# Three stages per layer in one stream: the joins between them rewritten

## The edit

The layer loop is written out in Python, so that layers are constants, and the barriers between stages go (one is left, ahead of the last cross-attention). In place of the barriers there are semaphore waits on what the stage before did with the same buffer. Each engine's tail slots of one stage are woven with the first slots of the next. The FFN's output moves from PSUM bank po to pv[0], and its last residual is added in the next layer's first slot. For layers 1 to 3, the first of the four low chunks is split in the FFN's last batch, as is the high part of the second; GpSimd splits the fourth chunk in slot 5 (in layers 1 to 3, slots 4 and 5) where it was slot 6, behind the slot's first division by the softmax sums where it was ahead of it, and the chunks' columns are rearranged. The waits below are examples; there are about twenty such `elif`/`else` branches.

```diff
-QK_AT = [4 * CH, 6 * CH, 7 * CH, 2 * CH]
-V_AT = [5 * CH, 5 * CH + 512, 3 * CH, 3 * CH + 512]
-LOW_ORDER = [0, 3, 2, 1]
+QK_AT = [4 * CH, 6 * CH, 7 * CH, 3 * CH]
+V_AT = [5 * CH, 5 * CH + 512, 2 * CH, 2 * CH + 512]
+LOW_ORDER = [0, 2, 3, 1]
+LOW_HI = ({0: (0, 1), 1: (2, 3), 2: (4, 5), 4: (6, 7)}, {1: (4,), 2: (5,), 3: (6,), 4: (7,)})
+LOW_LO = ({1: (0, 1), 2: (2, 3), 3: (4, 5), 5: (6, 7)}, {0: (2, 3), 2: (4,), 3: (5,), 4: (6,), 5: (7,)})
-        LOW_SLOT = {0: (0, 1), 1: (2, 3), 3: (4, 5), 5: (6, 7)}
...
         def a_slot_pe(pe, a, s, mode, b0=None):
...
                 if old(1):
                     pe.wait_ge(a_ex, N(1, 1))
+                elif a.l:
+                    pe.wait_ge(c_gl, a.past)
...
+            if b0:
+                b_scores_pe(pe, b0, 0, "first")
+                b_qk_pe(pe, 1, b0.uses + 1, b0.lns + 1, 0)
             if at(1):
                 turn(1)
                 out_of(1, 0)
...
+            if b0:
+                pe.wait_ge(ctx_b, b0.contexts + 1)
+                b_v_pe(pe, 0, b0.vuses + B_V_OF[0])
             if at(1):
                 out_of(1, 1)
...
         def a_slot_pool(pool, a, s, mode, b, l):
-            if mode == "first" and s - 1 in LOW_SLOT:
-                for i in LOW_SLOT[s - 1]:
-                    low_lo(pool, l, i)
             if new:
                 over_sum(0)
+                if mode == "first":
+                    for i in LOW_LO[l > 0].get(s, ()):
+                        low_lo(pool, l, i)
...
         def c_slot_act(act, a, m, mode):
+            if mode == "last" and a.l + 1 < L and m in (5, 6):
+                low_hi(act, a.l + 1, m - 5)
...
         def c_slot_pool(pool, a, m, mode, b):
+            if mode == "last" and a.l + 1 < L and m >= 6:
+                low_lo(pool, a.l + 1, m - 6)
...
-        def run(eng, stage, l, bar, pre, slot, slots, tails):
+        def batches(eng, stage, l, slot, begin=0):
             a = at(0)
-            pre(a)
-            for i in range(slots):
+            for i in range(begin, 8):
                 slot(a, i, "first", 0)
...
-            a = at(B)
-            for i in range(tails):
-                slot(a, i, "tail", B)
-            barrier(eng, bar)
...
-        def layers(eng, body):
-            with eng.Fori(0, L) as l:
-                body(l)
...
         def _(pe):
-            def body(l):
+            for l in range(L):
+                need = {2: 1, 3: 2, 5: 3, 6: 4}
                 def a_slot(a, s, mode, b):
-                    if mode == "first":
-                        need = {1: 3, 2: NA_HIGH + 1, 3: NA_HIGH + 2, 5: NA_HIGH + 3, 6: NA_HIGH + 4}
-                        if s in need:
-                            pe.wait_ge(w_lo, l * PER_LAYER + need[s])
+                    if mode == "first" and s == 1 and l == 0:
+                        pe.wait_ge(w_lo, 3)
+                    if mode == "first" and s in need:
+                        pe.wait_ge(w_lo, l * PER_LAYER + NA_HIGH + need[s])
                     a_slot_pe(pe, a, s, mode)
-                run(pe, 0, l, 3 * l + 1, lambda a: None, a_slot, NPAIR, 2)
-                run(pe, 1, l, 3 * l + 2, lambda a: None, lambda a, p, mode, b: b_slot_pe(pe, a, p, mode, b), NPAIR, 5)
-                run(pe, 2, l, 3 * l + 3, lambda a: None,
-                    lambda a, m, mode, b: c_slot_pe(pe, a, m, mode), 8, 3)
-            layers(pe, body)
+                batches(pe, 0, l, a_slot)
+                a, b0 = At(pe, l, B, 0), At(pe, l, 0, 1)
+                a_slot_pe(pe, a, 0, "tail", b0)
+                b_slot_pe(pe, b0, 1, "first", 0)
+                a_slot_pe(pe, a, 1, "tail")
+                batches(pe, 1, l, lambda a, p, mode, b: b_slot_pe(pe, a, p, mode, b), 2)
+                a, c0 = At(pe, l, B, 1), At(pe, l, 0, 2)
+                pe.wait_ge(w_lo, (l + 1) * PER_LAYER + NA_HIGH)
+                for m in range(5):
+                    c_slot_pe(pe, c0, m, "first", a)
+                batches(pe, 2, l, lambda a, m, mode, b: c_slot_pe(pe, a, m, mode), 5)
+                a = At(pe, l, B, 2)
+                c_slot_pe(pe, a, 0, "tail")
+                c_slot_pe(pe, a, 1, "tail")
+                if l + 1 < L:
+                    a_qk_pe(pe, 0, a.uses + 1, a.lns + 1)
+                c_slot_pe(pe, a, 2, "tail")
+                if l + 1 < L:
+                    a_v_pe(pe, A_V[7], a.vuses, a.lns + 1)
+            barrier(pe, 1)
             final_pe(pe)
```

More of the change, by code:

```diff
@@ L257, in __init__ @@
                 self.b, self.l = b, l
+                self.past = l * QK_USES
+                self.own = self.past + QK_USES
                 self.t = keep(l * B + b)
@@ L522, in a_slot_pe @@
                     pe.wait_ge(a_xr, a.t)
+                elif p == 0 and a.l:
+                    pe.wait_ge(b_xr, a.l * B)
                 for q in range(2):
@@ L553, in exp @@
                     act.wait_ge(a_tp, N(1, j))
+                elif a.l:
+                    act.wait_ge(c_gw, a.past)
                 for q in range(2):
@@ L562, in a_slot_act @@
                 exp(0)
+            if b0:
+                b_exp_act(act, b0, 0, "first")
             if mode == "first" and s == 2:
@@ L585, in a_slot_act, with a_slot_dve @@
                 a_v_act(act, A_V[s], a.vuses + A_VNTH[s])
+            if b0:
+                act.wait_ge(a_pv, a.heads - 4)
+                b_v_act(act, 0, b0.vuses + B_V_OF[0])
             if at(1):
                 halves_meet(1, 1)
-            if mode == "first" and s in LOW_SLOT:
-                for i in LOW_SLOT[s]:
+            if mode == "first":
+                for i in LOW_HI[a.l > 0].get(s, ()):
                     low_hi(act, a.l, i)
-        def a_slot_dve(dve, a, s, mode, b):
+        def a_slot_dve(dve, a, s, mode, b, b0=None):
             new, old = mode != "tail", (lambda k: s - k >= 0 or mode != "first")
@@ L614, in add @@
                     dve.wait_ge(a_ol, a.pairs + (s - k) - 1)
+                elif j == 0 and a.l:
+                    dve.wait_ge(b_ol, a.past)
                 r = slice(D * j, D * j + D)
@@ L626, in a_slot_dve @@
                 top(1)
+            if s == 0 and mode == "first" and a.l:
+                residual(dve, c_f2, a.past, c_xr, B - 1, a.l * 24, pv[0])
             if new:
@@ L630, in a_slot_dve @@
                 residual(dve, a_op, a.pairs, a_xr, b - 1, a.biases)
-            if mode == "first" and s == 1:
+            if mode == "first" and s == 1 and a.l == 0:
                 dve.wait_ge(x_rest, 16)
@@ L649, in a_slot_dve, with residual @@
                 add(1, 1)
[L650 to L654, removed]
+        def residual(dve, full, count, done, b, xbs, bank=po):
             dve.wait_ge(full, count)
             dve.wait_ge(xb, xbs)
-            dve.tensor_tensor(xs(b), po[:, :].rearrange("p (q c) -> p q c", q=2), xs(b), ALU.add)\
+            dve.tensor_tensor(xs(b), bank[:, :].rearrange("p (q c) -> p q c", q=2), xs(b), ALU.add)\
                 .then_inc(done, 1)
@@ L785, in b_slot_pe @@
                     pe.wait_ge(b_pl, N(4))
+                else:
+                    pe.wait_ge(a_pl, a.own * 2)
                 for j in range(2):
@@ L790, in b_slot_pe, with b_scores_pe, b_out_pe @@
                 last.then_inc(b_tp, 1)
[L791 to L803, removed]
+        def b_scores_pe(pe, a, p, mode):
+            old = lambda k: p - k >= 0 or mode != "first"
+            N = lambda k: a.pairs + (p - k) + 1
+            m = p % 2
+            pe.wait_ge(pj_free, a.uses + p + GIVEN)
+            if old(2):
+                pe.wait_ge(b_ex, N(2))
+            else:
+                pe.wait_ge(a_ex, a.own * 2 - 1 + p)
+            for q in range(2):
+                qs = slice(q * P, (q + 1) * P)
+                last = mm3(pe, sc[m][:, q * 2 * KP:(q + 1) * 2 * KP], (qkh[:, m, qs], qkl[:, m, qs]),
+                           (kbk[:, m, 0:2 * KP], kbk[:, m, 2 * KP:4 * KP]), True, True)
+            last.then_inc(b_sc, 1)
+        def b_out_pe(pe, a, p, mode):
+            new, old = mode != "tail", (lambda k: p - k >= 0 or mode != "first")
+            N = lambda k: a.pairs + (p - k) + 1
             if old(3) and (new or p - 3 < 0):
@@ L810, in b_slot_pe @@
                     pe.wait_ge(b_ot, a.pairs2 + (p - 4) * 2 + 2)
+                else:
+                    pe.wait_ge(a_ot, a.own * 2)
                 for j in range(2):
@@ L816, in b_slot_pe, with b_proj_pe @@
                 last.then_inc(b_pv, 1)
[L817 to L822, removed]
+        def b_proj_pe(pe, a, p, mode):
+            new, old = mode != "tail", (lambda k: p - k >= 0 or mode != "first")
+            N = lambda k: a.pairs + (p - k) + 1
             if old(5) and (new or p - 5 < 0):
@@ L833, in b_slot_pe, with b_exp_act @@
                 last.then_inc(b_op, 1)
+        def b_slot_pe(pe, a, p, mode, b):
+            b_turn_pe(pe, a, p, mode)
+            nxt = p == 7
+            if not (nxt and mode == "last"):
```

(156 more changed lines are left out.)

93 lines of the change are left out of this document (48 added, 45 removed).

## The program it belongs to

```python
for i in range(DEPTH):                       # DEPTH = 4
    q, k, v = jnp.split(_ln(x, ln1_g[i], ln1_b[i]) @ w_qkv[i], 3, axis=-1)
    x = _mha(_heads(q), _heads(k), _heads(v)) @ w_sa_o[i] + b_sa_o[i] + x
    q = _ln(x, ln2_g[i], ln2_b[i]) @ w_q[i]
    k, v = jnp.split(context @ w_kv[i], 2, axis=-1)
    x = _mha(_heads(q), _heads(k), _heads(v)) @ w_ca_o[i] + b_ca_o[i] + x
    h = _ln(x, ln3_g[i], ln3_b[i])
    x = jax.nn.gelu(h @ w_ff1[i] + b_ff1[i], approximate=False) @ w_ff2[i] + b_ff2[i] + x
# then softmax(x Wq (ctx Wk)^T / 16) (ctx Wv) Wo + x, and a layer norm
```

## Baseline

| what | us |
|---|---|
| median of three executions | 3449.79 |
| profiled execution | 3450.51 |
| its span in the profile | 3448.7 |
| TensorE (PE) busy | 3214.0 (93%) |
| VectorE (DVE) busy | 2645.1 (77%) |
| ScalarE (ACT) busy | 2454.0 (71%) |
| GpSimd (POOL) busy | 2196.3 (64%) |
| share of TensorE on the chain that ended last | 65% |

### Profiler output for the unedited kernel

The page is one execution under the profiler, slowest core; times in us unless marked ns, Lnnn a source line. Parts: engine busy times, 40 slices in busy tenths (PEclk is TensorE's granted clock), DMA queues, the critical chain, the costliest instruction groups (busy, mean ns, idle before and its releaser), DMA issues.

```text
span 3448.7 us, 87828 instructions
## 1 busy us (share of the span) xinstructions
PE 3214.0 (93%) x26618; PEld 3038.2 (88%) x26618; DVE 2645.1 (77%) x6604; ACT 2454.0 (71%) x8343; POOL 2196.3 (64%) x2718
## 2 busy tenths in 40 slices
PE   7999999988999989988899989999899999998888
PEld 6888899988888889988888889989788889998876
DVE  6888778856778878965787868876688877895677
ACT  6778778835777878853777768873677777883455
POOL 7777657756767757765777657766667765775211
PEclk9999989999999999999999989999999998999999
DMA  2000000000000000000000000000100000000100
GB/s 98 13 12 6 13 13 18 19 1 25 20 12 12 7 14 18 18 7 12 32 6 12 12 7 19 18 13 0 37 13 12 6 13 13 18 13 13 68 13 13
DMA packets 20723, 59.73 MB, mean 17 GB/s; under 512 B 3120, under 2 KB 7216, under 8 KB 20528
## 3 DMA queue, kind: packets, MB, share of 16 engines
q1 hardware_dynamic: 18656, 55.75, 4.8%
q10 hardware_dynamic: 1872, 1.62, 0.2%
HBM read 55.26 MB, written 2.10 MB: 17 GB/s over the span
## 4 chain that ended last, share of the span: by engine, by line
PE 65%; DVE 13%; issue 10%; ACT 9%; POOL 2%; DVEq 0%; DMA 0%; POOLq 0%; ACTq 0%; SPq 0%
PE sc L502 7%; PE pj L231 6%; PE pt L487 5%; PE pj L232 5%; PE pj L233 5%; PE po L231 4%; PE pv L477 3%; PE po L232 3%; PE po L233 3%; PE sc L231 3%; PE pv L478 2%; PE sc L233 2%; PE sc L232 2%; PE pv L232 2%; PE pv L231 2%
## 5 line engine op out<-in xcount | busy, mean ns | idle before, releaser
L683 POOL TENSOR_TENSOR prob<-prob,rsum 128x512 f32<-128x512 f32 x512 | 536.5, 1048 | 417.1 <-DVE rsum L604 416.6
L555 ACT ACTIVATE prob<-sc,nmax 128x256 f32<-128x256 f32 x1024 | 478.6, 477 | 216.4 <-DVE nmax L599 216.2
L608 DVE TENSOR_TENSOR ptl<-pt,pth 128x512 fp32r<-128x512 f32 x512 | 352.5, 688 | 135.0 <-ACT pth L543 125.9
L599 DVE TENSOR_REDUCE nmax<-sc 128x2 f32<-128x512 f32 x512 | 350.8, 686 | 88.8 <-PE sc L502 81.1
L672 POOL TENSOR_TENSOR otl<-otr,oth 128x256 fp32r<-128x256 f32 x512 | 377.8, 738 | 40.2
L543 ACT ACTIVATE pth<-pt 128x512 fp32r<-128x512 f32 x512 | 307.0, 600 | 106.5 <-PE pt L487 98.8
L933 POOL TENSOR_TENSOR prob<-prob,rsum 128x308 f32<-128x308 f32 x256 | 179.4, 701 | 301.9 <-DVE rsum L883 301.9
L477 PE MATMUL pv<-pth,vhl 128*128 128x256 f32 x1024 | 301.1, 316 | 55.4 <-DVE otr L616 51.4
L667 POOL TENSOR_TENSOR oth<-otr,ones 128x256 fp32r<-128x256 f32 x512 | 314.9, 615 | 57.2 <-DVE otr L616 45.7
L487 PE MATMUL pt<-ident,prob 128*128 128x128 f32 x2048 | 310.7, 274 | 28.8 <-POOL w0l L395 22.3
L866 ACT ACTIVATE prob<-sc,nmax 128x77 f32<-128x77 f32 x1024 | 319.1, 324 | 18.5 <-DVE nmax L894 12.4
(11 more groups left out here) (239 smaller groups left out, 13009.8 us busy)
## 6 DMA issues: line engine op xcount, KB each, us to landing
staged<-in_wts SPq DMA_DIRECT2D x83, 512.0 KB, 3.3
landed<-in_wts SPq DMA_DIRECT2D x11, 512.0 KB, 6.4
out_y<-otr SPq DMA_DIRECT2D x8, 256.0 KB, 2.1
xres<-in_x SPq DMA_DIRECT2D x1, 1792.0 KB, 12.4
brow<-in_rows ACTq DMA_DIRECT2D x4, 384.0 KB, 3.6
prob<-in_wts SPq DMA_DIRECT2D x2, 512.0 KB, 3.6
prob<-in_ctx_t SPq DMA_DIRECT2D x1, 312.0 KB, 5.4
brow<-in_ctx_t SPq DMA_DIRECT2D x1, 312.0 KB, 6.2
```

The costliest lines, as they stand in the source:

```text
L555: last = act.activation(prob[:, j, q * S:(q + 1) * S], sc[j][:, q * S:(q + 1) * S], ACT.Exp, bias=nmax[:, j, q:q + 1], accum_out=psums[:, ...
L599: dve.tensor_reduce(nmax[:, j, 0:2], sc[j][:, :].rearrange("p (q k) -> p q k", q=2), AX.X, ALU.max, negate=True).then_inc(a_mx, 1)
L608: dve.tensor_tensor(ptl[:, j, :], pt[j][:, :], f(pth[:, j, :]), ALU.subtract).then_inc(a_pl, 1)
L683: pool.tensor_tensor(v, v, rsum[:, j, 0:2].unsqueeze(2).to_broadcast([P, 2, S]), ALU.mult).then_inc(a_nm, 1)
```

## Forecast, written ahead of the run

TensorE bounds the stages but stands still at the joins, where nothing is at its limit. Of 40 + 32 + 23 + 33 = 128 us at stake, three quarters, 96 us, were taken: 3355 us, 8 in 10 between 3320 and 3395.

## Timing with the edit

New time over old: 0.9828, so faster.

The changed kernel takes 3389.77 us, the median of four executions (3385.47 to 3392.86), against 3449.82 us before: a ratio of 0.9828, 95% interval 0.981 to 0.9846. The kernel gained 60 us where 96 were forecast.

A forecast was written before the change was run, and what follows sets the result against it.

The forecast's parts named there:

- the joins self-attention to cross-attention: Second layer's join: 6.5 us idle plus missing clock, 10.0 us lost; four such joins put 40 us at stake, three quarters winnable.
- those from cross-attention to FFN: Second layer's join: 6.7 us idle plus missing clock, 8.0 us lost; four such joins put 32 us at stake.
- The wait for GpSimd's splits: TensorE's wait for low weights, 22.3 us over four layers, should nearly vanish with the last chunk split a slot earlier.
- the 25 forecast: Low-weight wait in self-attention's first batch: 8.3 us lost in the second layer, 33 us at stake over four, three quarters taken.
- the third term: Join from FFN to the next layer: 7.7 us lost at the second layer's, 23 us at stake over three.
- a GpSimd with room: FFN's last batch: some splits move in, small added work, since GpSimd has room there.
- the four forecast places: Three kinds of joins and the low-weight wait in self-attention's first batch: 40, 32, 23 and 33 us at stake.
- The clock came back with the idle time: At the joins the clock falls to half only after TensorE has idled, so it comes back with the idle time.
- The rival of the forecast: Some 36 written-out stretches each stalling 5.0 us for new code: 180 us more, 3534 us; given little, slower 0.04.

## Review

### Why the prediction was right in its direction, and 35 us too low

**The joins are where the time came from; that was right.** The forecast was three quarters of 40 us at the joins self-attention to cross-attention and of 32 us at those from cross-attention to FFN. Weaving the tail slots of a stage with the first slots of the next, with the barriers gone, took 28.6 us from the four joins self-attention to cross-attention (30 forecast) and 21.7 us from the four cross-attention to FFN (24 forecast). That is 50.3 of the 60.7 us by which the spans of the profiled executions differ, and it is the main cause of the measured outcome. With the weaving kept and the low weights split as before, the kernel took 3376.15 us, 76 us less than the kernel before took beside it; with barriers and loop kept and the splits alone moved, in every layer to the places that they have in the changed kernel's layer 0, it took 3469.22, 17 us more than before. So all of the gain lies with the woven joins and what goes with them, and the new places of the low weights' splits cost some 14 us. No run has the barriers gone or the layers written out without the weaving, so what each of the three is worth stays open.

**The step that failed: "The wait for GpSimd's splits ... should nearly vanish, since the last chunk is split a slot earlier".** TensorE's wait did vanish, from 22.3 to 1.8 us, but it turned into a wait of ScalarE for the transfer of the chunk, 3.0 us before and 33.5 us after. The forecast looked at whom TensorE waited for and not at what GpSimd's split in turn waits for: one staging buffer, so each chunk's transfer (3.7 to 5.3 us in the chain of waits) starts only when GpSimd has finished the chunk before. Asking for a chunk a slot earlier only moves the stop, unless the chain in front of it is earlier too. In layer 0 that chain was even later: GpSimd's part of the first chunk, put behind the slot's first division, began at 26.08 us where it had begun at 22.93, and ScalarE, which asked for the second chunk at the same place in its list, got to it at 34.07 us and not at 29.01. In layers 1 to 3 the first batch won 7.5 us, and layer 0 lost 5.1, where ScalarE stood 9.4 us for two chunks: 2.4 us instead of the 25 forecast (three quarters of 33).

**The same wait took the third term, the join from the FFN to the next layer: 0.6 us won instead of 17.** The forecast counted the splits that move into the FFN's last batch as little work for a GpSimd with room, and put ScalarE's wait in front of them at nothing. There the second chunk's high part stood on ScalarE ahead of the next layer's first value copy and exponential, and waited 4.6 to 4.7 us in each of three layers. In the trace of the join to the third layer, GpSimd was done with the first chunk at 1592.37, the transfer landed at 1596.29, ScalarE ran nothing from 1591.76 to 1596.37, and TensorE's clock fell to half. With that split alone moved behind the first slot, the three joins won 18.3 us and the kernel took 3367.07 us. With the fourth chunk's first half moved a slot later too, the rest of the first batches won 19.6 us and the kernel took 3359.45, which is 92.6 us less than before. Of the 87.6 us between the spans of these two, 82 come from the four forecast places: 28.9, 21.2, 17.1 and 14.7 of the 40, 32, 23 and 33 at stake. So about three quarters were to be had at the joins, less than half at the low weights, where layer 0 still loses about 5 us; no run mended that without undoing the rest.

ScalarE can't step over a split that waits: the work behind it stood for those 4.61 us. The Trainium skill says as much in "PSUM — Partial Sum Buffer", section "Engine vs sequencer instructions": the queues of ScalarE, VectorE and GpSimd are strictly first in, first out. The traces here agree.

**The clock came back with the idle time, as said.** At the join to the third layer the mean granted clock was 0.92 of 2.4 GHz before and after, and 1.00 with the second chunk's split moved behind the first slot; in the rest of that layer's first batch it was 0.94 before and after, and 1.00 with the fourth chunk's first half moved as well. There TensorE's busy time fell from 51.39 to 48.55 us for the same matmuls, 2.8 of the 4.3 us that the piece became shorter.

**The rival of the forecast, stalls for written-out code, did not come.** The two instruction queues moved 2.04 MB, less than the 2.36 before, and 14.1 us of issue time at three layer starts, 5.0 the longest, went with the loop's back edge; TensorE's matmuls had no such wait behind the other barriers. The Trainium skill, "Runtime: NRT & Kernel Launch", section "Instruction fetch mechanics", has a taken branch to code that isn't at hand stall for its fetch; the wait at the back edge, and its absence after, agree, though no run here undid the writing-out alone.

**Not forecast, and partly luck:** some 7 us in the rest of the run, 2.3 in the steady cross-attention batches, 3.8 in the FFN's (13.15 us a batch before, 13.0 after), 2.0 from the last FFN batch on, where 18 matmuls of 0.12 us each are no longer run. Nearly as much (6.8 us) came with the old places of the splits, so it belongs to the weaving, the written-out layers or the FFN's other PSUM bank; which of these was not tried. Without these 7 us the kernel would have taken about 3397 us, just outside the forecast range, so that the range held is in part luck.

### What to carry to other kernels

When an engine waits for prepared data, follow the chain back to its first link before moving the consumer's part: here buffer, transfer, ScalarE, GpSimd, TensorE. A step put earlier into an in-order list, ahead of work that others need, must have its input there by then; the wait it brings is not on the engine that used to wait, so look at the list of waits of the engine that got the work. And cut both traces at an event that occurs once per batch: a total of 60 us hid 50 won at two kinds of joins, and some 30 that were within reach elsewhere.

### What the runs showed of the hardware that had not been expected

Right behind the second chunk's wait, at the join from FFN to self-attention, ScalarE loads a table between the FFN's gelu and the first exponential, 1.28 us on the chain that ended last in each of the three joins.

The same join costs different amounts in one run: with barriers, self-attention to cross-attention took 59.8, 56.6, 60.2 and 60.2 us from transpose to transpose in the four layers, with the same instructions. The granted clock tells the second layer, the short one, from the third; windows of the kernel before, the first two of the second layer:

```profile
1237.80:1248.00 10.20, 8.26 (x36) 7.62 (x37) 2.48 (x7) 2.33 (x12) 3.50 (x4) 0.50 0.01 1
1248.00:1258.20 10.20, 8.73 (x71) 8.03 (x71) 7.22 (x24) 7.48 (x35) 2.26 (x4) 1.00 0.01 2
...
2039.90:2050.10 10.20, 8.30 (x36) 7.65 (x37) 2.48 (x7) 2.33 (x12) 3.46 (x4) 0.50 0.01 1
2050.10:2060.30 10.20, 9.76 (x46) 9.38 (x46) 4.83 (x18) 5.34 (x25) 2.16 (x4) 0.50 0.00 0
```

In the second layer the clock is at half for one such stretch at the join, in the third for two, though TensorE is busy for 9.76 of the 10.20 us of the second. Why they differ no run shows. In the woven kernel these joins still vary from 49.4 to 54.0 us, so single differences of some us there between two runs mean nothing by themselves.
